# Head transposes take queries before keys, ScalarE does all their copies, a shorter inverse square root, and ranks of three tiles at once

## The edit

- The first round of transposes takes query pairs 0 to 3, the second query pairs 4 and 5 and key pairs 0 and 1, the third key pairs 2 to 5. Before, keys came first. The first round waits for the queries' parts alone, the second for the keys' parts.
- ScalarE copies every transposed head. Before, VectorE copied half of the third round (64 partitions of the queries).
- The inverse square root of the second stage: a guess and 7 dependent operations (a cubic round and a Newton round) in place of a guess and 9 (three Newton rounds). It runs three times in a turn.
- The ranks of the gate: one comparison of each kind over three tiles, in place of one for each tile; 5 instructions in place of 11, twice in a turn.

```diff
@@ TensorE, transposes
-                units = ([(H, p) for p in range(4)], [(H, 4), (H, 5), (0, 0), (0, 1)], [(0, p) for p in range(2, 6)])
+                units = ([(0, p) for p in range(4)], [(0, 4), (0, 5), (H, 0), (H, 1)], [(H, p) for p in range(2, 6)])
                 for u in range(GT):
                     if n == 0:
+                        pe.wait_ge(s_hi2, g * (2 * GT) + (2 * u + 1))
+                        pe.wait_ge(s_lo2_q, g * GT + (u + 1))
+                    if n == 1:
                         pe.wait_ge(s_hi2, g * (2 * GT) + (2 * u + 2))
-                        pe.wait_ge(s_lo2_q, g * GT + (u + 1))
                         pe.wait_ge(s_lo2_k, g * GT + (u + 1))
@@ TensorE, scores
                             pe.wait_ge(s_st2, g * (3 * GT) + (2 * GT + u + 1))
-                            pe.wait_ge(s_q_bd2, g * GT + (u + 1))
@@ ScalarE, copies
+            def queries(g, u, pairs, src):
+                for e in range(2):
+                    own = slice(64 * e, 64 * e + 64)
+                    last = act.activation(q_bd2[own, u, pairs, e, :], src[own, 0:(pairs.stop - pairs.start) * T].rearrange(
+                        "p (h s) -> p h s", s=T), ACT.Copy)
+                return last
             def heads_t(g):
                 for u in range(GT):
                     act.wait_ge(s_st2_ps, g * (3 * GT) + (u + 1))
-                    act.activation(k_st2[:, u, 0:4, :].rearrange("p h s -> p (h s)"), bank[2 * u][:, :], ACT.Copy)\
+                    queries(g, u, slice(0, 4), bank[2 * u]).then_inc(s_st2, 1)
+            def heads_t_middle(g):
+                for u in range(GT):
+                    act.wait_ge(s_st2_ps, g * (3 * GT) + (GT + u + 1))
+                    queries(g, u, slice(4, 6), bank[2 * u + 1])
+                    act.activation(k_st2[:, u, 0:2, :].rearrange("p h s -> p (h s)"), bank[2 * u + 1][:, 2 * T:4 * T],
+                                   ACT.Copy).then_inc(s_st2, 1)
+            def heads_t_rest(g):
+                for u in range(GT):
+                    act.wait_ge(s_st2_ps, g * (3 * GT) + (2 * GT + u + 1))
+                    act.activation(k_st2[:, u, 2:6, :].rearrange("p h s -> p (h s)"), bank[2 * u][:, :], ACT.Copy)\
                         .then_inc(s_st2, 1)
@@ VectorE, inverse square root
-                for _ in range(NEWTON):
-                    link(dve.scalar_tensor_tensor(out=w, in0=y, scalar=-0.5, in1=y, op0=ALU.mult, op1=ALU.mult))
-                    link(dve.tensor_tensor(w, w, v, ALU.mult))
-                    link(dve.scalar_tensor_tensor(out=y, in0=w, scalar=1.5, in1=y, op0=ALU.add, op1=ALU.mult))
+                link(dve.tensor_tensor(w, y, y, ALU.mult))
+                link(dve.tensor_tensor(w, w, v, ALU.mult))
+                link(dve.scalar_tensor_tensor(out=w, in0=w, scalar=-10.0 / 3.0, in1=w, op0=ALU.add, op1=ALU.mult))
+                link(dve.scalar_tensor_tensor(out=y, in0=w, scalar=5.0, in1=y, op0=ALU.add, op1=ALU.mult))
+                link(dve.scalar_tensor_tensor(out=w, in0=y, scalar=-27.0 / 1024.0, in1=y, op0=ALU.mult, op1=ALU.mult))
+                link(dve.tensor_tensor(w, w, v, ALU.mult))
+                link(dve.scalar_tensor_tensor(out=y, in0=w, scalar=9.0 / 16.0, in1=y, op0=ALU.add, op1=ALU.mult))
@@ VectorE, copies (removed, with its call at the head of a turn)
-            def heads_t(g):
-                for u in range(GT):
-                    dve.wait_ge(s_st2_ps, g * (3 * GT) + (2 * GT + u + 1))
-                    dve.tensor_copy(q_bd2[64:128, u, 2:6, 1, :], bank[2 * u][64:128, :].rearrange(
-                        "p (h s) -> p h s", h=4)).then_inc(s_q_bd2, 1)
@@ VectorE, ranks
-                for r in range(GT):
-                    other = values[:, r, :][:, None, :].broadcast_to([T, n, n])
-                    own = values[:, r, :][:, :, None].broadcast_to([T, n, n])
-                    dve.tensor_tensor(cmp[:, r, :, :], other, own, ALU.is_gt)
-                    last = dve.tensor_tensor(eq[:, r, :, :], other, own, ALU.is_equal)
-                link(last)
-                for r in range(GT):
-                    last = dve.tensor_tensor(eq[:, r, :, :], eq[:, r, :, :], tri, ALU.mult)
-                link(last)
+                other = values[:, :, None, :].broadcast_to([T, GT, n, n])
+                own = values[:, :, :, None].broadcast_to([T, GT, n, n])
+                dve.tensor_tensor(cmp, other, own, ALU.is_gt)
+                link(dve.tensor_tensor(eq, other, own, ALU.is_equal))
+                link(dve.tensor_tensor(eq, eq, tri[:, None, :, :].broadcast_to([T, GT, n, n]), ALU.mult))
```

More of the change, by code:

```diff
@@ L344, in vit_block @@
         s_st2_ps = sem("s_st2_ps")
-        s_q_bd2 = sem("s_q_bd2")
         s_sc2_ps = sem("s_sc2_ps")
@@ L1324, in heads_t @@
                     act.wait_ge(s_st2_ps, g * (3 * GT) + (u + 1))
-                    act.activation(k_st2[:, u, 0:4, :].rearrange("p h s -> p (h s)"), bank[2 * u][:, :], ACT.Copy)\
-                        .then_inc(s_st2, 1)
+                    queries(g, u, slice(0, 4), bank[2 * u]).then_inc(s_st2, 1)
             def heads_t_middle(g):
@@ L1343, in heads_t_rest @@
                     act.wait_ge(s_st2_ps, g * (3 * GT) + (2 * GT + u + 1))
-                    act.activation(q_bd2[0:64, u, 2:6, 0, :], bank[2 * u][0:64, :].rearrange(
-                        "p (h s) -> p h s", h=4), ACT.Copy).then_inc(s_st2, 1)
+                    act.activation(k_st2[:, u, 2:6, :].rearrange("p h s -> p (h s)"), bank[2 * u][:, :], ACT.Copy)\
+                        .then_inc(s_st2, 1)
             def exponentials(g, n):
@@ L2107, in turn @@
                 front = loads is not None
-                heads_t(i + 1)
                 maxima(i + 1)
@@ L2240 @@
 FIRST_STEPS = IMAGES * STEPS_OF_AN_IMAGE
-STEPS_OF_FIRST_GROUP = 68
-STEPS_OF_A_GROUP = 66
+STEPS_OF_FIRST_GROUP = 58
+STEPS_OF_A_GROUP = 60
 def kernel(**inputs):
```

## The computation

```python
h = _L0_tok_ref(x, ...)                          # patches, layer norm, attention inside an image
h = jnp.concatenate([cls_tok broadcast, h], axis=1)              # 64 x 198 x 192
h = h + _L0_attn_ref(_layernorm(h), ...)         # unit queries and keys, 12 heads of 16
h = h + _L0_ffn_ref(_layernorm(h), ...)          # gate, 8 experts, best 2, shared expert

# _L0_attn_ref
qkv = x @ in_proj_weight.T + in_proj_bias
attn = jnp.einsum('nhld,nhmd->nhlm', _normalize(q), _normalize(k))
attn = softmax(attn * exp(min(logit_scale, LOGIT_SCALE_MAX)))
o = einsum('nhlm,nhmd->nhld', attn, v) * head_scale
return o @ out_w.T + out_b

# gate of _L0_ffn_ref: two of four groups by their sums, then two of the eight experts
_, gidx = jax.lax.top_k(group_scores, 2)
_, idx = jax.lax.top_k(s, 2)
```

## Where the time went without the edit

| | |
|---|---|
| time, median of 3 runs | 3694.24 us (3690.85 to 3696.44) |
| time of the profiled execution | 3691.72 us |
| its span | 3689.9 us |
| TensorE matmul busy | 3106.6 us (84%), 28231 instructions |
| VectorE busy | 2490.0 us (67%), 8314 instructions |
| ScalarE busy | 1963.7 us (53%), 5023 instructions |
| GpSimd busy | 825.8 us (22%), 803 instructions |
| mean granted TensorE clock | 0.921 of full speed |
| granted clock 2300 to 2500 us | 0.86 |

### Its profile

The page is one execution under the profiler, slowest core; times in us unless marked ns, Lnnn a source line. Parts: engine busy times, 40 slices in busy tenths (PEclk is TensorE's granted clock), DMA queues, the critical chain, the costliest instruction groups (busy, mean ns, idle before and its releaser), DMA issues.

```text
span 3689.9 us, 85391 instructions
## 1 busy us (share of the span) xinstructions
PE 3106.6 (84%) x28231; PEld 2638.6 (72%) x28232; DVE 2490.0 (67%) x8314; ACT 1963.7 (53%) x5023; POOL 825.8 (22%) x803
## 2 busy tenths in 40 slices
PE   6798998998988989986888888888888888599994
PEld 5677777777777777774677677767666667488884
DVE  4666666666666666664777777777777777566662
ACT  2455555555555555554555555555555555266663
POOL 1100000000000000001122222222222222278785
PEclk8999999999999999997888888888888888699997
DMA  2111010010110110100101110000000010266667
GB/s 68 44 33 33 25 33 29 29 33 25 33 33 25 33 33 25 33 20 11 37 27 32 33 30 27 27 27 27 27 27 27 27 27 27 60 104 102 100 103 151
DMA packets 138873, 151.47 MB, mean 41 GB/s; under 512 B 19633, under 2 KB 122049, under 8 KB 138472
## 3 DMA queue, kind: packets, MB, share of 16 engines
q1 hardware_dynamic: 96664, 106.97, 10.7%
q0 software_dynamic: 40608, 40.93, 7.1%
q10 hardware_dynamic: 1392, 0.94, 0.1%
HBM read 85.03 MB, written 73.47 MB: 43 GB/s over the span
## 4 chain that ended last, share of the span: by engine, by line
PE 53%; DVE 28%; issue 9%; ACT 7%; SPq 1%; DVEq 1%; POOL 0%; DMA 0%; POOLq 0%; ACTq 0%
PE bank L603 7%; PE bank L1112 6%; DVE row_max L1796 5%; PE bank L823 4%; PE bank L701 3%; PE bank L983 3%; PE bank L707 3%; PE bank L629 3%; ACT work_r L1204 2%; PE bank L883 2%; PE bank L1131 2%; DVE work_r L1924 2%; PE bank L888 2%; PE bank L690 2%; PE bank L826 2%
## 5 line engine op out<-in xcount | busy, mean ns | idle before, releaser
L1222 ACT ACTIVATE work<-bank 99x396 f32<-99x396 f32 x768 | 347.0, 501 | 540.5 <-PE bank L707 539.5
L1796 DVE TENSOR_REDUCE row_max<-bank 99x2 bf16<-99x396 f32 x768 | 401.0, 563 | 112.3 <-PE bank L690 107.2
L1559 POOL TENSOR_TENSOR work_r<-work,work_r 99x384 fp32r<-99x384 f32 x128 | 110.0, 876 | 1462.8 <-ACT work_r L1204 1462.8
L1653 POOL DMA_INDIRECT acc<-work x216 | 337.6, 1563 | 110.5 <-ACT work L1502 56.3
L701 PE MATMUL bank<-work_r 128*99 128x396 f32 x768 | 318.2, 414 | 39.6 <-DVE row_max L1796 29.6
L690 PE MATMUL bank<-work_r 128*99 128x198 f32 x1536 | 262.4, 280 | 88.2 <-DVE row_max L1796 82.3
L848 PE MATMUL bank<-ident_sb,work_r 128*128 128x128 f32 x1188 | 237.6, 377 | 117.7 <-POOL work_r L1595 117.7
L848 PEld LDWEIGHTS bank<-ident_sb,work_r 128*128 128x128 f32 x1188 | 206.4, 201 | 150.9 <-ACT work_r L1319 104.4
L707 PEld LDWEIGHTS bank<-neg_ident,row_max 99*99 99x99 bf16 x3072 | 266.3, 127 | 42.7
L1355 ACT ACTIVATE work<-bank 64x256 f32<-64x256 f32 x594 | 227.3, 383 | 110.2 <-PE bank L900 98.6
L603 PE MATMUL bank<-work 128*99 128x192 f32 x1536 | 282.4, 335 | 1.2 <-ACT work L1180 1.2
(11 more groups left out here) (239 smaller groups left out, 7637.7 us busy)
## 6 DMA issues: line engine op xcount, KB each, us to landing
work<-in_x SPq DMA_DIRECT2D x64, 588.0 KB
work<-slots SPq DMA_DIRECT2D x216, 97.0 KB, 2.2
h_dram<-work SPq DMA_DIRECT2D x64, 148.5 KB
acc<-work SPq DMA_DIRECT2D x198, 48.0 KB
out<-acc SPq DMA_DIRECT2D x4, 2376.0 KB, 20.3
work<-h_dram SPq DMA_DIRECT2D x195, 48.0 KB, 2.2
acc<-work POOLq DMA_INDIRECT x216, 3.6
slots<-work,slot_i POOLq DMA_INDIRECT x198
```

The lines of the kernel that those rows point to most:

```text
L1222: act.activation(probs[:, pair_slot(u, p), b, :], bank[4 + b][0:B, 0:2 * SEQ], ACT.Exp)\
L1653: pool.indirect_dma_start(acc[:, :], bass.IndirectOffsetOnAxis(ap=xs[:, r, b, ROW - 1:ROW].bitcast(U32), axis=0), y_x[:, r, b, :], None, c ...
L1796: dve.tensor_reduce(row_max[:, u, b, 2 * p:2 * p + 2], bank[2 + b][0:B, 0:2 * SEQ].rearrange("p (e s) -> p e s", e=2), AX.X, ALU.max).then ...
```

## Expected

The prediction took the second stage's chain of waits, changing engine inside a turn, as the bound: 1.3 + 0.5 + 0.2 = 2.0 us for each of 32 turns, 64 us, less a tenth, 58 us, giving 3636 us, range 3610 to 3672.

## Timing with the edit

The edit saved 2.9% of the run time.

The changed kernel takes 3586.09 us (median of 4 runs, 3577.79 to 3589.71) against 3692.55 us of the kernel before (3685.54 to 3696.44). The ratio is 0.9711, 95% interval 0.9688 to 0.9733: 106 us less, outside the range of the prediction. The profiled execution took 3589.71 us, with a span of 3587.9 us.

A forecast was written before the change was run, and what follows sets the result against it.

The forecast's parts named there:

- The shorter chain, 64 us: Second stage's chain of waits: 1.3 + 0.5 + 0.2 = 2.0 us less for each of 32 turns, 64 us.
- Three copies leaving VectorE, and a shorter root in the layer norm, bring the row maxima forward by 1.3 us.: Layer norm to row maxima: maxima start when ScalarE's last copy ends, near 2478 and not 2479.33, about 1.3 us a turn.
- The root between the norms and the unit heads, 0.5 us.: Inverse square root over 72 elements, on the chain: two dependent steps of 232 ns fewer, with gaps 0.5 us a turn.
- The second layer norm, counted at 0.2 us: Root over 3 elements ahead of the next group's transposed rows: 0.4 us saved, counted at half, 0.2 us a turn.
- The ranks, nothing: Gate ranks lose twelve small operations a turn, but VectorE idles 3 us before the reciprocal that follows: no gain.
- I take off a tenth, as denser TensorE work may get a lower clock: Deduction from the whole 64 us gain for a possibly lower TensorE clock, leaving 58 us.

## Afterwards

### Why the prediction was wrong

The forecast was 3636 us, 58 us less than before, from 2.0 us for each of 32 turns, 64 us, less 6 us for a lower clock. Measured were 3586 us, 106 us less. The main cause is the chain of waits inside a turn, 2.1 us shorter: 1.1 us by the new order with all copies on ScalarE, 1.0 us by the shorter inverse square root, 65 us over the 31 turns after the first. Another 28 us came from TensorE's clock. A turn runs from the unit heads of one group to those of the next; "late" is all that lies behind its first 12.9 us, and low clock is time of TensorE at 1.2 GHz instead of 2.4.

- **The shorter chain, 64 us, held.** Turns without low clock in their later part went from 42.1 to 40.0 us, 2.11 us each, where 2.0 were forecast. With the new order and copies alone such a turn took 41.0 us, with the shorter root alone 41.1 us: 1.07 and 1.05 us, which add up to the whole.
- **Three copies leaving VectorE, and a shorter root in the layer norm, bring the row maxima forward by 1.3 us.** They came 1.6 us earlier (13.7 to 12.1 us of a turn), 1.1 us with the new order and copies alone and 0.5 us with the shorter root alone. ScalarE took the added copies mostly in time in which it had waited, as forecast; it ended at 11.8 us of the turn, 0.5 us earlier than before. But the forecast let the maxima start where ScalarE's last copy ends, and that is not what they wait for: with the new order and copies alone ScalarE also ended at 11.8 us and the maxima started at 12.6. They wait for scores, which TensorE computes behind the third round of transposes, the layer norm and the transposed experts' input. That the sum came near is in part luck.
- **The root between the norms and the unit heads, 0.5 us.** From the last norm to the unit heads it went from 3.13 to 2.64 us: 0.5 us.
- **The second layer norm, counted at 0.2 us: nothing.** It ended 0.4 us sooner after the maxima (8.4 to 8.0 us), but from the maxima to the projections of the next group a turn at full clock kept its length (28.3 less 13.7 us before, 26.7 less 12.1 us after). The transposed rows between them wait for the shared expert's last product on VectorE, which ended 11.5 us after the start of the maxima in both kernels.
- **The ranks, nothing: held.** They were done 0.86 us earlier after the maxima, and the reciprocal that follows started 20.7 us after the maxima as before: the rest became idle time. No run has the ranks alone.
- **"I take off a tenth, as denser TensorE work may get a lower clock": this step failed.** The clock gave, where it was to take. Before, about every second turn took 46.7 us and not 42.1, because TensorE ran its dense later part at a mean granted clock of 0.85 instead of 1.00. After the change the long turns take mostly 41.6 us, with 0.94. Low clock in the later parts fell from 160 to 85 us, and what it adds from 71 to 43 us: 28 us gained, where 6 us were to be lost.

The spans of the two profiled executions differ by 102.0 us: 31 turns of 2.1 us make 65.4 us (from 42.10 and 39.99); 28.2 us are less late low clock; 3.1 us come before the first turn, 1.0 us in it, and 4.3 us behind the last, and these 8.4 us stay unexplained (two kernels with the same code ahead of the first turn differ there by 2.3 us). The main cause is the shorter chain; the second, a good quarter, is the clock, and it is this one that the forecast had with the wrong sign.

That the clock is a cause of its own was shown by useless work. Five more transposes of the identity around the scores of the kernel before left its 42.1 us turns as they were and made the whole 30 us faster (3656 us, where the kernel before took 3686 us beside it; late low clock 160 to 82 us). Fourteen more at the head of its turns removed the low clock there, which had cost nothing, and brought a longer one into the dense part (362 us): 3777 us, where the kernel before took 3682 us beside it. Also, with the new order and copies alone the kernel took 3591.0 us (0.974 of before, the whole change 0.971), though its turn at the same clock is 1.0 us longer: it had 14 us of late low clock, the whole change 85. So the 1.0 us a turn that the root gives on top of the new order, 32 us in all, was for the most part given back by the clock; between the two profiled executions, 3588.6 and 3587.9 us, nothing of it was left.

What stays open: why a given turn gets a late low stretch. Less idle time of TensorE ahead of the scores halved the late low clock with the length of the turn at full clock unchanged. But with the new order and copies alone TensorE idled 0.6 to 1.6 us there in 30 of 31 turns, and only 3 turns had a late stretch. In the changed kernel 21 of 25 late stretches start at the end of another idle time or within 1 us after it: 1.7 us, at about 22 us of the turn. Every kernel here has one of 1.6 to 1.7 us there, and no run fills it. The shorter root alone shortened the turn by 1.0 us, took away most of the idle time ahead of the experts' input as well (mostly 0.3 to 1.0 us before, at most 0.3 after), and had 34 us of late low clock in one of its two fastest executions. So neither idle time decides by itself, whether the turn's length has a part in it is not shown, and no run separates them.

### What to carry to other kernels

Where neighbouring rounds of a loop take different times for the same instructions, compare the granted clock of their parts before summing durations; the difference is a stake that any change of timing can win or lose, so a forecast needs it as a spread to both sides and not as a deduction. Weigh low clock by where it falls: here it cost nothing under a wait, and 0.42 to 0.51 of its length in a dense stretch. And when work moves to another engine, order the pieces so that the added ones fall into that engine's waits: the same move cost 1% in the old order, and together with the new one the kernel gained 2.6%.

### What the runs showed of the hardware

- TensorE's clock fell once in every turn at the head, during or after idle times of 1.6 to 3 us, and filling part of these with transposes kept it at 2.4 GHz there in most turns (mean clock of the first 12.9 us 1.00 instead of 0.74; low clock there 212 to 24 us).
- In the kernel before the low clock was displaced, not removed, by filling the head of its turns: 188 us less there came with 201 us more in their later parts. In the changed kernel it was removed, 139 us less at the head and 28 us less later.
- Turn lengths lock into patterns. Before, 46.7 and 42.1 us alternated; with the new order and copies alone nearly all turns took 41.0 us; with the head filled in the kernel before, groups of five to seven turns ran 47.8 to 48.1 us, broken by one of 43.7. A change that shortened the turn by 1 us changed the pattern, and with it up to 64 us of the total (71 less 7).
